# Attention steps with the next step's values in a tile of their own, and turnings, projections and norms at other places of the step

## What was changed

The values are written by VectorE to a new tile vnext, one step ahead (FV; FU for step 0), and ScalarE copies them into va in slot 1, after the last context of the step before. The tile kf goes from four buffers to two. The tables move the x works: FT to slot 0, FQ to slots 1 and 2, FV to slot 5, FN to slots 6 and 7, BW to slots 6 and 7. At the start the clearing of va goes from VectorE to GpSimd, and all four turnings of step 0 (FM) stand before the first features. The sums of squares go to slot 3, the Newton rounds of the norm to slot 4, the layernorm's moments and guess to slot 0.

```diff
-        kf = sb("kf", [P, 4, TOK])
+        kf = sb("kf", [P, 2, TOK])
+        vnext = sb("vnext", [P, BATCH, D])
...
-        SLOTS_OF_X = {0: ((A_, "FN", 1), (B_, "FN", 3), (C_, "BO", 2)),
-                      1: ((A_, "BC", 0), (C_, "FV", 0), (C_, "FV", 1)),
-                      2: ((A_, "FT", 0), (A_, "FT", 1), (B_, "BO", 3), (C_, "FQ", 0), (C_, "FQ", 1)),
-                      3: ((A_, "FQ", 2), (B_, "FQ", 3), (C_, "BC", 1)),
+        SLOTS_OF_X = {0: ((A_, "FT", 0), (A_, "FT", 1), (C_, "BO", 2)),
+                      1: ((A_, "FQ", 0), (B_, "FQ", 1), (C_, "BC", 0)),
+                      2: ((A_, "FQ", 2), (B_, "FQ", 3)),
+                      3: ((A_, "BO", 3),),
                       4: (),
-                      5: ((C_, "BW", 0),),
-                      6: ((B_, "FN", 0), (B_, "FN", 2), (C_, "BW", 1)),
-                      7: ((A_, "BO", 0), (C_, "BO", 1))}
-        FIRST_OF_X = {0: ((Z_, "FV", 0), (Z_, "FV", 1), (Z_, "FT", 0), (Z_, "FT", 1), (Z_, "FM", 0), (Z_, "FM", 1), (Z_, "FQ", 0),
-                          (A_, "FN", 1), (B_, "FN", 3), (C_, "FQ", 1)),
+                      5: ((A_, "FV", 0), (A_, "FV", 1), (B_, "BO", 0), (C_, "BC", 1)),
+                      6: ((A_, "FN", 0), (A_, "FN", 2), (B_, "BO", 1), (C_, "BW", 0)),
+                      7: ((A_, "FN", 1), (A_, "FN", 3), (C_, "BW", 1))}
+        FIRST_OF_X = {0: ((Z_, "FU", 0), (Z_, "FM", 0), (Z_, "FM", 2), (Z_, "FU", 1), (Z_, "FT", 0), (Z_, "FT", 1),
+                          (Z_, "FM", 1), (Z_, "FM", 3), (Z_, "FQ", 0), (A_, "FQ", 1)),
...
             def body(i):
-                if is_step(i - 1):
-                    gp.wait_ge(s["res_in"], 16 * i)
-                    gp.tensor_tensor(xb[:], xb[:], bo[:].unsqueeze(1).to_broadcast([P, BATCH, D]), ALU.add).then_inc(s["xb_ready"], 1)
...
+                if is_step(i - 1):
+                    gp.wait_ge(s["res_in"], 16 * i)
+                    gp.tensor_tensor(xb[:], xb[:], bo[:].unsqueeze(1).to_broadcast([P, BATCH, D]), ALU.add).then_inc(s["xb_ready"], 1)
                 if not isinstance(i, int) or 1 <= i < LAST:
-                    split_expert_weights(i, range(2, EPER - 1))
+                    split_expert_weights(i, range(1, 2))
...
                 if u == 0:
-                    pe.wait_ge(s["x_free"], x_index(i, "FV", 1) + 1)
+                    pe.wait_ge(s["va_ready"], i + 1)
...
                 wait(act, "pair_done", n - 3)
+                wait(act, "kt_done", n - 1)
...
+            def next_values(i):
+                if isinstance(i, int) and i == 0:
+                    act.wait_ge(s["va_cleared"], 2)
+                    act.wait_ge(s["x_free"], x_index(0, "FU", 1) + 1)
+                else:
+                    act.wait_ge(s["x_free"], x_index(i - 1, "FV", 1) + 1)
+                    act.wait_ge(s["pair_done"], PAIRS * i)
+                act.activation(va[:, :, :, 0:HD], vnext[:].rearrange("p b (h d) -> p b h d", h=HEADS1), ACT.Copy).then_inc(s["va_ready"], 1)
...
-                            wait(ve, "pair_done", PAIRS * step)
-                            v_bias = bq[:, 2 * D:].rearrange("p (h d) -> p h d", h=HEADS1).unsqueeze(1).to_broadcast([P, 2, HEADS1, HD])
-                            ins = ve.tensor_tensor(va[:, 2 * a:2 * a + 2, :, 0:HD], src.rearrange("p (b h d) -> p b h d", b=2, h=HEADS1),
-                                                   v_bias, ALU.add)
+                        elif name in ("FU", "FV"):
+                            if a == 0:
+                                wait(ve, "va_ready", step)
+                            ins = ve.tensor_tensor(vnext[:, 2 * a:2 * a + 2, :], src.rearrange("p (b n) -> p b n", b=2),
+                                                   bq[:, 2 * D:].unsqueeze(1).to_broadcast([P, 2, D]), ALU.add)
...
-                    if is_step(i - 2) and not last_rows(i) and t == 1:
+                    if is_step(i - 2) and not last_rows(i) and t == 0:
                         rows.turn(i - 2)
                         rows.n = BATCH
                         row_moments(rows)
-                    if front and t == 4:
-                        squares(norm, i + 1, 1)
-                        norm_guess(norm)
-                    if front and t == 5:
-                        norm_newton(norm, False)
-                        norm_newton(norm, True)
-                        norm.end()
...
+                    if front and t == 3:
+                        squares(norm, i + 1, 1)
+                        norm_guess(norm)
+                    if front and t == 4:
+                        norm_newton(norm, False)
+                        norm_newton(norm, True)
+                        norm.end()
...
-            ve.memset(va[:], 0.0).then_inc(s["cleared"], 1)
             ve.memset(state[:], 0.0).then_inc(s["cleared"], 1)
```

More of the change, by code:

```diff
@@ L1131, in phase_attention @@
         names = ("weights_in", "x_in", "res_in", "cleared", "prev_ready", "prev_out",
-                 "x_done", "x_hi", "x_free", "sq_ready", "rnorm_ready", "first_qn", "qn_ready", "feat_done", "clip_done", "exp_done",
+                 "x_done", "x_hi", "x_free", "sq_ready", "rnorm_ready", "first_qn", "va_cleared", "va_ready", "qn_ready", "feat_done", "clip_done", "exp_done",
                  "score_done", "mask_done", "kt_done", "kr_ready", "pair_done", "state_new", "ot_ready", "xb_ready",
@@ L1151, in phase_attention @@
                       4: (),
-                      5: ((C_, "BW", 0),),
-                      6: ((B_, "FN", 0), (B_, "FN", 2), (C_, "BW", 1)),
-                      7: ((A_, "BO", 0), (C_, "BO", 1))}
-        FIRST_OF_X = {0: ((Z_, "FV", 0), (Z_, "FV", 1), (Z_, "FT", 0), (Z_, "FT", 1), (Z_, "FM", 0), (Z_, "FM", 1), (Z_, "FQ", 0),
-                          (A_, "FN", 1), (B_, "FN", 3), (C_, "FQ", 1)),
-                      1: ((A_, "FQ", 2), (B_, "FQ", 3)),
-                      2: (), 3: (), 4: (), 5: (),
-                      6: ((B_, "FN", 0), (B_, "FN", 2)),
-                      7: ((A_, "BO", 0), (C_, "BO", 1))}
+                      5: ((A_, "FV", 0), (A_, "FV", 1), (B_, "BO", 0), (C_, "BC", 1)),
@@ new lines, in phase_attention @@
+                      6: ((A_, "FN", 0), (A_, "FN", 2), (B_, "BO", 1), (C_, "BW", 0)),
+                      7: ((A_, "FN", 1), (A_, "FN", 3), (C_, "BW", 1))}
+        FIRST_OF_X = {0: ((Z_, "FU", 0), (Z_, "FM", 0), (Z_, "FM", 2), (Z_, "FU", 1), (Z_, "FT", 0), (Z_, "FT", 1),
+                          (Z_, "FM", 1), (Z_, "FM", 3), (Z_, "FQ", 0), (A_, "FQ", 1)),
+                      1: ((A_, "FQ", 2), (B_, "FQ", 3)),
+                      2: (), 3: (), 4: (),
+                      5: ((A_, "FV", 0), (A_, "FV", 1), (B_, "BO", 0)),
+                      6: ((A_, "FN", 0), (A_, "FN", 2), (B_, "BO", 1)),
+                      7: ((A_, "FN", 1), (A_, "FN", 3))}
@@ L1161, in phase_attention @@
+        LAST_OF_X = {0: ((C_, "BO", 2),), 1: ((A_, "BC", 0),), 2: ((C_, "BO", 3),), 3: ((C_, "BC", 1),),
+                     4: ((C_, "BW", 0),), 5: ((A_, "BW", 1),), 6: (), 7: ()}
         HI = ("FT", "FN", "FM", "BC")
-        LATER = (("FT", 0), ("FT", 1), ("FQ", 0), ("FQ", 1), ("FQ", 2), ("FQ", 3), ("FN", 0), ("FN", 2))
+        LATER = (("FT", 0), ("FT", 1), ("FQ", 0), ("FQ", 1), ("FQ", 2), ("FQ", 3), ("FV", 0), ("FV", 1),
+                 ("FN", 0), ("FN", 1), ("FN", 2), ("FN", 3))
         EARLIER = (("BO", 2), ("BO", 3), ("BC", 0), ("BC", 1), ("BW", 0), ("BW", 1))
@@ L1174, in x_list @@
         def x_list(i):
-            slots = FIRST_OF_X if isinstance(i, int) and i == 0 else SLOTS_OF_X
+            slots = FIRST_OF_X if isinstance(i, int) and i == 0 else LAST_OF_X if last_rows(i) else SLOTS_OF_X
             return [(t, point, name, a) for t in range(PAIRS) for point, name, a in slots[t] if is_step(step_of(i, name, a))]
@@ L1185, in x_before @@
             return count(2) * i + (x_before(1, kinds) - count(1))
-        ALL = ("FT", "FQ", "FV", "FN", "FM", "BO", "BC", "BW")
+        ALL = ("FT", "FQ", "FU", "FV", "FN", "FM", "BO", "BC", "BW")
         def x_events(i):
@@ L1241, in stack @@
             def stack(i, half):
-                k1 = (i, "FN", 3) if half else (0, "FM", 1) if isinstance(i, int) and i == 0 else (i - 1, "FN", 2)
+                k1 = (0, "FM", 2 + half) if isinstance(i, int) and i == 0 else (i - 1, "FN", 2 + half)
                 sp.wait_ge(s["x_free"], x_index(*k1) + 1)
@@ L1253, in body @@
                     stack(i, 1)
+                if is_step(i - 2):
+                    sp.wait_ge(s["x_free"], x_index(i - 1, "BW", 1) + 1)
+                    sp.dma_start(xb[:], x2[i - 1]).then_inc(s["res_in"], 16)
                 if isinstance(i, int) and i == LAST:
@@ L1266, in body @@
                     stack(i + 1, 0)
-                if is_step(i - 1) and (not isinstance(i, int) or i < STEPS):
-                    sp.wait_ge(s["x_free"], x_index(i, "BW", 1) + 1)
-                    sp.dma_start(xb[:], x2[i]).then_inc(s["res_in"], 16)
```

(79 more changed lines are left out.)

## What the kernel has to compute

```python
def _L1_attn_ref(x, Wqkv, bqkv, Wout, bout, omega, quad_nodes, quad_weights):
    qkv = x @ Wqkv + bqkv                      # 4 x 1024 rows of 256, 16 heads of 16
    q, k, v = heads(split(qkv))
    # features: x / norm(x), projected by omega, clipped, exp: 64 per head
    qf, kf = _features(q, ...), _features(k, ...)
    def step(carry, inp):                      # chunks of 128 tokens
        kv_cur = jnp.cumsum(kv_prod, axis=2) + kv_state[:, :, None]
        k_cur = jnp.cumsum(k_ch, axis=2) + k_state[:, :, None]
        ctx = jnp.einsum('bhtf,bhtfd->bhtd', q_ch, kv_cur)
        den = jnp.maximum(jnp.einsum('bhtf,bhtf->bht', q_ch, k_cur), 1e-06)
        return ((kv_cur[:, :, -1], k_cur[:, :, -1]), ctx / den[..., None])
    ...
    return out @ Wout + bout
x = _layernorm(x + _L1_attn_ref(x, ...))
```

## Baseline

| What | us |
|---|---|
| measured, median of 3 (range) | 1460.28 (1456.12 to 1461.38) |
| profiled execution, its span | 1456.94, 1455.3 |
| TensorE, VectorE, ScalarE, GpSimd busy over the span | 1351.5, 926.7, 684.9, 547.3 |
| one attention step, 485 to 540: TensorE, VectorE, ScalarE, GpSimd busy | 49.99, 44.79, 27.43, 26.16 |
| granted TensorE clock in that step | 1.00 of full |
| attention stage | about 321 to 785 |

### Profiler output for the unedited kernel

One profiled execution on the slowest core, in us unless ns is written; L12 is line 12 of the kernel. 1 busy time (PEld: TensorE's weight loads), 2 busy tenths in 40 slices (PEclk: granted clock), 3 DMA queues, 4 the chain that ended last, 5 costly groups with the idle time before them and its releaser, 6 DMA issues. The chain is left out here.

```text
span 1455.3 us, 33730 instructions
## 1 busy us (share of the span) xinstructions
PE 1351.5 (93%) x12000; PEld 1186.4 (82%) x12000; DVE 926.7 (64%) x1947; ACT 684.9 (47%) x1258; POOL 547.3 (38%) x500
## 2 busy tenths in 40 slices
PE   6989999987989899888898999999999999999995
PEld 5778888875767677767676988888899999999984
DVE  4757767677777877877875464444555555555547
ACT  2356676543544544554454433222355555555533
POOL 0144555451345454354311007422344444444421
PEclk7699999999999999999999999999999999999998
DMA  6343343115546636647345404633688888888885
GB/s 226 123 146 111 111 147 112 67 37 128 129 121 172 178 120 180 162 127 187 102 128 201 181 30 157 265 105 122 177 230 232 233 234 235 234 236 234 250 260 204
DMA packets 113086, 241.29 MB, mean 166 GB/s; under 512 B 21617, under 2 KB 77297, under 8 KB 105841
## 3 DMA queue, kind: packets, MB, share of 16 engines
q1 hardware_dynamic: 88768, 185.05, 41.9%
q0 software_dynamic: 23088, 54.31, 13.2%
q10 hardware_dynamic: 1152, 0.93, 0.2%
HBM read 150.23 MB, written 64.84 MB: 148 GB/s over the span
## 5 line engine op out<-in xcount | busy, mean ns | idle before, releaser
L2696 PE MATMUL ps<-e_xhl,s_whl 128*128 128x256 f32 x1848 | 245.7, 282 | 0.2 <-DVE e_g L2775 0.2
L2696 PEld LDWEIGHTS ps<-e_xhl,s_whl 128*128 128x128 f32 x1848 | 231.0, 189 | 0.4 <-issue 0.4
L2078 PE MATMUL ps<-s_xhl,s_whl 128*128 128x512 f32 x660 | 164.1, 397 | 1.4 <-PEq L1094 1.4
L2527 POOL DMA_INDIRECT xs<-e_y,e_slot_id x78 | 122.3, 1568 | 92.6 <-ACT e_y L2561 73.7
L499 POOL TENSOR_TENSOR b_hhl<-b_h,b_hhl 128x512 fp32r<-128x512 f32 x64 | 94.2, 1475 | 140.3 <-ACT b_hhl L750 119.8
L2078 PEld LDWEIGHTS ps<-s_xhl,s_whl 128*128 128x128 f32 x660 | 121.8, 190 | 26.4 <-issue 1.8
L2675 PE MATMUL ps<-s_whl,e_ghl 128*128 128x256 f32 x936 | 139.4, 285 | 0.5 <-issue 0.5
L2775 DVE TENSOR_TENSOR e_g<-ps,e_act_h 128x256 f32<-128x256 f32 x156 | 66.2, 424 | 112.4 <-ACT e_act_h L2574 111.2
L2675 PEld LDWEIGHTS ps<-s_whl,e_ghl 128*128 128x128 f32 x936 | 122.0, 189 | 0.9 <-issue 0.7
L594 PE MATMUL ps<-b_w,b_hhl 128*128 128x256 f32 x768 | 105.4, 287 | 7.6 <-DVE b_turned_rows L854 5.4
L1560 ACT ACTIVATE c_qf<-c_cf,fc 128x512 f32<-128x512 f32 x64 | 46.3, 723 | 137.3 <-DVE c_cf L1695 137.3
(11 more groups left out here) (382 smaller groups left out, 2719.3 us busy)
## 6 DMA issues: line engine op xcount, KB each, us to landing
s_whl<-wlo SPq DMA_DIRECT2D x38, 1024.0 KB, 5.1
s_fs<-s_stage SPq DMA_DIRECT2D x192, 128.0 KB, 2.6
s_whl<-wlo SPq DMA_DIRECT2D x38, 512.0 KB, 3.7
c_eraw<-in_expert_w POOLq DMA_DIRECT2D x24, 512.0 KB, 5.1
wlo<-c_elo POOLq DMA_DIRECT2D x24, 512.0 KB, 3.1
wall<-in_expert_w SPq DMA_DIRECT2D x8, 1536.0 KB, 10.0
xg<-b_zeros POOLq DMA_DIRECT2D x13, 780.0 KB, 4.0
e_xr<-xg SPq DMA_DIRECT2D x39, 260.0 KB, 3.8
```

The source lines that it names most:

```text
L2078: mm = pe.matmul(ps[:, H + 2 * (m % 2) + w, :], whl[:, wp, e, lo:lo + P], xhl[:, k, xp, kd, :], start=q == 0, stop=q == 3 * KD - 1)
L2527: gp.indirect_dma_start(xs, bass.IndirectOffsetOnAxis(ap=slot_id[:, i, b:b + 1], axis=0), y[:, k, b, :], None, compute_op=ALU.add).then_in ...
L2696: mm = pe.matmul(ps[:, H + m, w * SLOT:(w + 1) * SLOT], whl[:, k, wp, lo:lo + P], xhl[:, k, xp, kd, :], start=q == 0, stop=q == 3 * KD - 1)
```

## Timing with the edit

New time over old: 0.9752, so faster.

The changed kernel takes 1421.14 us (1419.68 to 1423.47) against 1458.2 us for the kernel before in the same rounds: a ratio of 0.9752, 95% interval 0.9715 to 0.9789. It is 37 us faster; 1447 us had been forecast with a range of 1434 to 1462, so the direction was right and the size was missed. The profiled execution took 1420.41 us, its span is 1418.8 us, 36.5 us shorter than before.

The account below looks back on a forecast made before the run. The prediction took TensorE to set the attention stage's pace, with VectorE close behind. It summed 20 us from two waits plus 4 at the start less 11 for VectorE to 13 us gained: 1447 us, range 1434 to 1462 us.

Parts of the forecast that it names:

- only TensorE's idle time can be won: Attention stage, 485 to 540 us: TensorE is busy 49.99 of 55 us, so only some 5 us idle per step can be won.
- the two waits: Attention stage: TensorE idles 12.1 us for normed queries and keys, 7.7 us for values leaving PSUM; up to 20 us gained.
- the values leave PSUM late: Attention stage: values leave PSUM only when the last pair stops reading their tile, so turning the next rows waits, 7.7 us.
- VectorE's bunched work: Pairs 0, 3 and 4: clips and masks come later, TensorE waits 1 to 2 us per step, 7 to 14 over seven steps.
- small moments of up to 1.06 us: Pair 0 of each attention step: the layernorm's small moments, up to 1.06 us each, fall behind the row statistics on VectorE.
- the start would give 3 to 5 us: Kernel start: values wait for a clearing until 324.79 us, second features come at 339.98 us; 3 to 5 us back.

## Afterwards

### Why the direction was right and the size was not

The forecast was 13 us faster, 1447 us; measured were 37 us faster, 1421.14 us. The main cause of the outcome is that TensorE's works and the orders of VectorE, GpSimd and ScalarE were moved together. With the layernorm's moments, the Newton rounds and GpSimd's addition moved and nothing else, in the kernel before, the time was 1449.39 us, a ratio of 0.992; with TensorE's moves, the values' tile and the copy, but the other three engines' old orders, 1452.94 us, a ratio of 0.9964; with all, 0.9752. The two parts by themselves give about 12 and 5 us (0.008 and 0.0036 of 1459.6 and 1457.7 us), together 37. What they give together is an attention step of 51.7 us at full clock, where the step before took 55.2 to 59.6 us at a clock of 0.94 to 1.00. The division isn't clean: the second run keeps the changed start and the later load of the residual rows, the first has neither, and the first leaves GpSimd's splits, the second square sum and ScalarE's normalising at their old places. So about 20 us appear only when all stand together, and how they divide among the single moves stays open; the largest single one that was measured is the place of GpSimd's addition to the residual rows, whose return to the front of its step in the changed kernel cost 13 us (1434.51 us). The forecast had no term for it.

- That only TensorE's idle time can be won, since it is busy for 50 of 55 us. This step failed, and it is the largest miss. In steps 2 to 6 its busy time fell by 10.1 us with the same works, 8.8 of them in the three steps whose granted clock was 0.94 to 0.97 before; it is 1.00 in all after. Before, scores that followed a wait of 1.80 us took 1.75 us instead of 1.16. The stretch that the forecast read, 485 to 540 us, had a clock of 1.00. The slices of the page before show the clock in tenths, where a mean of 0.94 reads as 9 like a mean of 0.99; a table by steps would have shown it. The Trainium skill, "TensorE: Matmul & The Clock Gate", section "What's actually happening", names two states, 1.2 and 2.4 GHz, set by how busy TensorE has been; the trace agrees, with a granted clock of 0.50 after a wait of 5.33 us in the kernel before with moments and Newton rounds moved.
- That the two waits, 12.1 us for normed queries and keys and 7.7 us for the values' eviction, would go. They went. But their sum was no price of its own: with two Newton rounds put back later in the changed kernel, the first wait came back with 11.3 us and the kernel took 1423.65 us, 2.5 us more, as other waits for VectorE went in exchange.
- That the values leave PSUM late because the last pair still reads their tile. Wrong. VectorE reached them late, behind small layernorm operations of which GpSimd's subtraction held one for 2.43 us instead of 0.15; in none of steps 2 to 6 did their eviction wait for the last pair. So the second tile ends no wait itself; it lets the next rows be turned and projected one to two slots earlier.
- That VectorE's bunched work would take back 1 to 2 us per step. The size was nearly right: TensorE's remaining waits, all for VectorE in slots 5 and 6, are 10.4 us in steps 2 to 6, 2.1 us per step. But it was charged against the two large waits alone, 16.3 us in these steps. Smaller ones, for exponentials (3.1), a bank (3.4), the state (1.7) and a load (1.0), 9.2 us together, stood beside them before and went too.
- That small moments of up to 1.06 us would crowd slot 0. Wrong in the size: the mean of 1.06 us was made of two that GpSimd held for 2.43 and 2.44 us and three of 0.15 us. At their new place, with GpSimd's addition moved away, they take 0.16 us each.
- That the start would give 3 to 5 us. It gave none: the first clip of the features comes at 336.37 us instead of 335.25. Yet the ends of the stage paid more: step 0 is 5.4 us shorter, at a granted clock of 0.93 instead of 0.86, and step 7, which no longer projects values or turns normed rows, 4.5 us; that work is done a step earlier throughout, and so in the end in step 0, which had room for it, with TensorE busy for 41 of 49 us before.

Of the 24 us that the sum lacked, TensorE's busy time in steps 2 to 6, mostly the clock, is 10.1 us, and the smaller waits there are 9.2 us. The rest, about 5 us, lies outside these steps, which gave 11.7 us (37.0 less 25.3) where the sum comes to about 7: the 4 us of the start, and 3.5 of the 19.8 us of the two waits, less the 0.6 us that VectorE was still to take back there.

### What to carry to other kernels

In engines that run in order, a wait's total in the profile is no price: take it away and the next engine in line can show the same time under another name, as 12.1 us for GpSimd became 10.4 us for a bank when the Newton rounds alone were moved. (That run still won 11 us, but 8.3 of them in TensorE's busy time, at a clock of 1.00.) Move producer and consumer together, and look for the one early instruction that waits for a load, since all behind it wait too: here its place was worth 13 us. For a kernel bound by TensorE, read the granted clock per step, not per slice: short waits cost their length and can cost again in the works that follow.

### What the runs showed of the hardware

- A VectorE operation of 4 columns, 0.15 to 0.17 us alone, took up to 2.4 us beside a GpSimd operation of 128x1024 elements that reads SBUF. That holds for operations with two inputs in SBUF (2.43 us) and for scalar ones with a single input (2.35 us). Where the two meet differs by step and by run: with moments and Newton rounds moved in the kernel before, two such operations in a row went with steps of 61 us, where steps without them took 54.6.
- Waits of nearly the same length are not equal to the clock: in the kernel before, the granted clock was 0.60 in the 4.2 us after one of 1.73 us, and 1.00 in the 3.0 us after one of 1.74 us, both for the normed rows.
